# Products that nobody reads, placed in TensorE's order in two attentions

## The diff under test

A new helper, `keep_busy`, waits until the bank TURN_BANK has been read, and then issues products of two constant 128x128 float32 tiles into it, which no instruction reads. It is called in three places: 16 products after the first set's maxima are turned (in layer 3 after the work of the first token's row), 3 ahead of every later turn of maxima, in place of the wait that stood in `turn_max`, and at score steps at least two steps after the last turn, as many as the step has pieces and at least one. Counted over the plan of the kernel, that is 16 + 21 + 93 products in layer 2 and 16 + 21 + 58 in layer 3. What the kernel computes is the same.

```diff
+            def turn_read(use):
+
+                kind, k = use
                 if kind == "max":
                     pe.wait_ge(s("att_msplit"), a.after("msplit") + k + 1)
                 else:
                     pe.wait_ge(s(n + "_oread"), k + 1)
+
+            def turn_free(use):
+                if use in a.turn_before:
+                    turn_read(a.turn_before[use])
+
+            def keep_busy(use, count):
+
+                if use:
+                    turn_read(use)
+                for _ in range(count):
+                    pe.matmul(ps[:, TURN_BANK, 0:P], ident[:], ones[:], start=True, stop=True)
...
             def turn_max(i):
+                if i:
+                    keep_busy(a.turn_before["max", i], 3)
                 pe.wait_ge(s("att_neg"), a.after("neg") + i + 1)
-                turn_free(("max", i))
                 pe.transpose(ps[0:a.mrows, TURN_BANK, 0:P], negm[:, 0:a.mrows], ident[:]).then_inc(s("att_mturn"), 1)
...
+            keep_busy(("max", 0), 16)
+            turned, at = ("max", 0), -1
             for k, items in enumerate(a.rows_beside):
+                pieces = [x for x in items if x[0] == "piece"]
+                turns = [x for x in items if x[0] != "piece"]
+                if k >= at + 2 and k < a.nsteps:
+                    keep_busy(turned, max(1, len(pieces)))
+                if turns:
+                    turned, at = turns[-1], k
                 if k < a.nsteps:
                     scores(k)
```

## What the kernel has to compute

```python
# layer 2: causal attention with a slope per head
q, k, v = (to_heads(q), to_heads(k), to_heads(v))          # 16 heads of 8
scores = jnp.einsum('bhqd,bhkd->bhqk', q, k) * scale
scores = scores + alibi_bias(H, L)[None]
attn = jax.nn.softmax(scores, axis=-1)
ctx = jnp.einsum('bhqk,bhkd->bhqd', attn, v)
...
# layer 3: two attention maps, q and k turned by rotary tables
attn1 = jnp.einsum('bhid,bhjd->bhij', q1, k1) * scale
attn2 = jnp.einsum('bhid,bhjd->bhij', q2, k2) * scale
probs = jax.nn.softmax(attn1, axis=-1) - lam * jax.nn.softmax(attn2, axis=-1)
out = jnp.einsum('bhij,bhjd->bhid', probs, v)
```

## The kernel as it stood

| | before |
|---|---|
| device time, median of 3 | 680.28 us |
| the profiled execution | 682.06 us, span of its slowest core 680.3 us |
| spans of the 8 cores | 662.5 to 680.3 us |
| mean granted clock of the 8 cores | 0.790 to 0.815 |
| TensorE busy | 492.0 us (72%), 3060 instructions |
| VectorE busy | 405.5 us (60%) |
| ScalarE busy | 235.6 us (35%) |
| the chain that ended last | PE 48%, DVE 24%, issue 9%, ACT 8%, DMA 6% |

### One profiled run, no edit

How to read it: one execution, slowest core, us unless ns; L and a number is a source line. 1 busy time by engine, 2 the same in 40 slices (tenths; PEclk the granted TensorE clock), 3 DMA queues, 4 the chain that set the end, 5 groups by cost and what they waited for, 6 DMA issues and landing times.

```text
span 680.3 us, 8050 instructions; the slowest of 8 cores (662.5 to 680.3 us)
## 1 busy us (share of the span) xinstructions
PE 492.0 (72%) x3060; PEld 233.0 (34%) x3060; DVE 405.5 (60%) x849; ACT 235.6 (35%) x346; POOL 85.1 (13%) x132
## 2 busy tenths in 40 slices
PE   3924667569752888889888699999635477887774
PEld 2512333255321434333323444444211213333342
DVE  5897554644453887565640455455795288668603
ACT  3501332210120254445457222222232036446571
POOL 1021111100101122010110100000040111111300
PEclk9955677758885698786798799999767759669995
DMA  7300005616069200000000551000059900000000
GB/s 220 98 1 0 0 0 110 215 27 102 0 159 188 27 2 3 1 2 1 2 2 5 193 154 66 0 0 1 15 183 163 118 0 2 1 1 1 3 1 8
DMA packets 26188, 35.33 MB, mean 52 GB/s; under 512 B 5134, under 2 KB 19158, under 8 KB 25870
## 3 DMA queue, kind: packets, MB, share of 16 engines
q1 hardware_dynamic: 23078, 34.67, 21.4%
q0 software_dynamic: 3072, 0.16, 0.3%
HBM read 27.39 MB, written 7.27 MB: 51 GB/s over the span
## 4 chain that ended last, share of the span: by engine, by line
PE 48%; DVE 24%; issue 9%; ACT 8%; DMA 6%; POOL 3%; SPq 2%; POOLq 0%; ACTq 0%; DVEq 0%
PE ps L639 10%; DVE mcol L1204 7%; ACT work L1029 6%; PE ps L876 4%; PE ps L885 4%; PE ps L887 4%; PE ps L598 4%; PE ps L623 4%; PE ps L650 2%; DVE stats L1275 2%; DVE xn L1286 2%; DMA work<-gates 2%; PE ps L759 1%; POOL qs L471 1%; DMA ks<-kd 1%
## 5 line engine op out<-in xcount | busy, mean ns | idle before, releaser
L1204 DVE TENSOR_REDUCE mcol<-ps 128x2 f32<-128x1024 f32 (+3 forms) x160 | 165.6, 1061 | 74.0 <-PE ps L582 38.5
L1029 ACT ACTIVATE work<-ps 128x1024 f32<-128x1024 f32 (+3 forms) x160 | 137.2, 897 | 168.4 <-PE ps L623 97.5
L598 PE MATMUL ps<-ks,qs 48*128 48x512 bf16 (+4 forms) x320 | 67.7, 431 | 39.0 <-ACT work L1029 19.7
L639 PE MATMUL ps<-work 128*32 128x256 f32 (+3 forms) x896 | 90.9, 510 | 1.7 <-ACT work L1029 1.4
L471 POOL DMA_DIRECT2D qs<-mpart x96 | 49.4, 522 | 263.4 <-DVE mpart L1222 263.2
L623 PE MATMUL ps<-qs,ks 51*128 51x256 bf16 (+2 forms) x448 | 64.0, 342 | 24.4 <-DMA qs<-mpart 11.6
L1688 POOL TENSOR_TENSOR rstd<-var,mhalf 128x4 f32<-128x4 f32 (+1 forms) x21 | 21.7, 1033 | 274.4 <-DVE var L1281 227.2
L623 PEld LDWEIGHTS ps<-qs,ks 51*128 51x128 bf16 (+1 forms) x448 | 20.1, 102 | 89.5 <-issue 35.9
L679 PE MATMUL ps<-ident,xn 128*128 128x128 f32 x72 | 19.7, 432 | 30.4 <-DVE xn L1286 29.7
L1554 DVE TENSOR_TENSOR work<-work,ps 128x512 f32<-128x512 f32 x32 | 21.9, 686 | 32.6 <-PE ps L887 29.4
L582 PE MATMUL ps<-half 64*128 64x128 bf16 x512 | 40.2, 246 | 0.0
(11 more groups left out here) (256 smaller groups left out, 634.0 us busy)
## 6 DMA issues: line engine op xcount, KB each, us to landing
work<-gates SPq DMA_DIRECT2D x22, 256.0 KB, 6.4
work<-in_vpad SPq DMA_DIRECT2D x2, 2048.0 KB, 13.3
w<-in_w SPq DMA_DIRECT2D x1, 3072.0 KB, 24.7
kd<-work SPq DMA_DIRECT2D x6, 384.0 KB, 3.4
ks<-kd SPq DMA_DIRECT2D x4, 576.0 KB, 15.7
kd<-work SPq DMA_DIRECT2D x6, 256.0 KB, 3.5
work<-in_wmod SPq DMA_DIRECT2D x1, 1152.0 KB
work<-in_rope SPq DMA_DIRECT2D x1, 1024.0 KB, 4.9
```

The lines of the kernel that those rows point to most:

```text
L598: last = pe.matmul(ps[:, 2 * a.buffer[use] + half, 0:keys], q_stack(a, qt // a.otiles)[rows, at, qt % a.otiles * P:(qt % a.otiles + 1) * P ...
L639: last = pe.matmul(ps[row:row + STRIP, AV_BANK, f:a.qwidth], v[:, unit // a.maps, kt + j, sl], pslots[:, k % PSLOTS, sl % HALVES, j * a.qw ...
L1029: act.activation(pslots[:, k % PSLOTS, :, f:CH], ps[:, buffer:buffer + 2, f:CH], ACT.Exp).then_inc(s(n + "_exp"), 1)
L1204: dve.tensor_reduce(columns[:, i % 2, :, duo, qt % a.otiles, pc], ps[:, buffer:buffer + 2, 0:keys], AX.X, ALU.max).then_inc(s(n + "_mx"), 1)
```

## Forecast, written ahead of the run

The prediction took TensorE to bound the attentions at half clock and VectorE's maxima mostly at full clock. From 680 us, 30 recovered by the clock and 21 of exposed products gave 671, rounded to 670 us, 8 times in 10 between 653 and 690.

## On the chip

Slower: a run takes 3.8% more time than it did.

The changed kernel takes 703.97 us (median of 4, 701.49 to 708.83) against 679.27 us before: ratio 1.0379, 95% interval 1.0327 to 1.0431. It is slower by 24.7 us. Medians are over all runs of a kernel, while ratios and their intervals leave out slow runs, most of them runs in which the cores of one die were granted a lower clock; a difference of medians and a ratio can so differ a little.

A forecast was written before the change was run, and what follows sets the result against it.

The forecast's parts named there:

- The clock: Both attentions: if it stays high, 100 us at half clock hold some 90 us of products taking 45; about 30 us come off.
- The first waits: Two first waits, one of 10 us with TensorE working 0.47: the 32 products there end on nobody's path.
- The price of a product: Turns of maxima and score steps: 277 ns each from a transpose's row, 53 us for 193 products at full clock.
- The exposed share: The 193 products outside the first waits: 47 us of idle time swallows much, 40% exposed, 21 us.
- The sum: Whole kernel: 680 - 30 + 21 = 671, rounded to 670 us.
- The way to the other side: DVE-bound turns: clock still falls, products cost double, 25 to 30 us exposed against 12 recovered, about 695 us; slower by over 1%: 0.22.

## Looking back

### Why the prediction was wrong

**The outcome.** A faster kernel was forecast, 670 us with a range up to 690; the kernel became 24.7 us slower, 703.97 us. The main cause is the TensorE time of the products at score steps: with these 151 alone and none elsewhere the kernel took 698.38 us (ratio 1.0299), with the other 74 alone 678.33 us (1.0004), and with the waits of the helper and no product 683.33 us (1.0078).

**The clock (held).** I expected it to stay high and to give back about 30 us. It rose from 0.80 to 0.95 in the attention of layer 2 and from 0.80 to 0.88 in that of layer 3, as means of the cores. Two cores of one execution of the kernel with the 74 products alone, which ran the same instructions at 0.91 and 0.83, took 158.4 and 168.5 us for layer 2, 1.2 us for 0.01, and the difference is TensorE's busy time and not waiting; by that slope the rise of 0.154 + 0.082 is worth about 28 us. This is an estimate, over a range somewhat wider than the pairs that give the slope, and pairs of cores of the kernel before give 1.4 and 1.7 us for 0.01, so it may be more. The Trainium skill, TensorE: Matmul & The Clock Gate, What's actually happening, says of the gate's ratio that "K is binary", half rate or full; the trace agrees, with stretches at 0.50, stretches at 1.00, and values between only where a window holds both.

**The first waits (a small miss).** I had put the 32 products there at nothing. On the slowest core that holds: they ended 2.8 us (layer 2) and 3.0 us (layer 3) before the scores, which waited for a transfer. But on three of the cores in layer 2 and on six in layer 3 the scores follow right behind the products, without a wait. From the first turn of maxima to the first scores the mean of the 8 cores is 7.8 us before and 9.1 after in layer 2, 12.9 and 13.8 in layer 3: some 2 us in all. Five cores had needed 6.3 us in layer 2 before, which is less than the 1.5 us until the products start and the 5.3 to 6.5 us that the sixteen take.

**The price of a product (the first step that failed by much).** I took 277 ns from the row of a transposition, which I called of the same size and type, and so 53 us for the 193 products outside the first waits. A float32 product is two instructions, each with a load of 128 columns of weights (189 ns); the transposition is one, with a load of 16 or 8 columns (85 ns before). The 225 products held TensorE for 97.2 us, 0.43 us each, and 86.5 us outside the first waits. The profile before had a sign of it: the 40 products of 128x128 float32 that spread the gates stood there as 80 instructions, two for each (its group is busy 11.9 us, 0.30 us a product where they follow one another):

```profile
L822 PE MATMUL ps<-ident,route x80: 273/275/421, 147.0 to 397.3; 128*128 128x128 f32 x80
```

And the row's 277 ns is the duration of one instruction, which the next can overlap, not the time for which it holds the engine. The 0.43 us are a little high in the same way: a lone product's two instructions last 0.49 us together, and the next instruction starts 0.42 us after their start.

**The exposed share (the second).** I put it at 40%, arguing that 47 us of idle time would swallow much and that at the full clock VectorE mostly sets the pace. It is about 60 to 65%: the chain that ended last passes through the added products for 8% of 702.3 us, 56 of 86.5; with bf16 products of 512 columns in the same places, busy 78.2 us in place of 97.2 at the same clock, the kernel was 11.8 us shorter, 0.62 of the difference; and with 151 more of these at the steps, 32 us of them, it grew by 20 to 23 us. Nor has VectorE more of the chain at the higher clock: 22% where it had 24%, while TensorE's share rose from 48% to 53%. A product at a step stands behind the work that an exponential releases and ahead of the scores that ScalarE waits for, and in the late part of layer 2 the chain's rounds pass through it: 3.31 us from exponential to exponential, 0.42 of them the product.

**The sum again.** 680 - 28 from the clock + 54 of exposed products (86.5 x 0.62) is 706 us; measured 704. With the two wrong terms it had been 680 - 30 + 21. That it closes within 2 us is partly luck: neither the 28 nor the 54 is known that well, and the 2 us of the first waits are not in it.

**The way to the other side that I named** was that the clock would still fall, with about 695 us. It was not what happened: the clock held, and the kernel lost all the same.

**What stays open.** With the waits in place and no product the kernel took 683.33 us, 0.8% over before (0.2 to 1.4%), while the stages of its profiled execution are longer by 1.8 us and shorter by 0.8 us. Whether the waits cost anything in themselves is not settled, and at most they are a small part. What a held clock returns is an estimate too: no run holds the clock without adding work, so the 28 us rest on cores that differed in clock within one execution.

### What to carry to other kernels

Work that only keeps a clock up is paid on the path wherever it stands between a release and the work that somebody waits for, and what it returns is bounded by the share of time at the low clock: here, by estimate, 28 us returned and about 54 paid. Put such work where the engine waits for something long, keep it shorter than the shortest such wait (in the two first waits it was longer on several cores, and cost some 2 us), and compare at every other place the round's own length at both clocks with the filler's. Even the 74 products in the first waits and ahead of turns of maxima, which raised the clock of the two stages from 0.80 to 0.86, made nothing faster (ratio 1.0004): the groups ahead of the turns stood on the chain and about used up what the clock gave. Read a matmul's price from the union of its group divided by the calls, and count its instructions for each call; the duration of one instruction, or of a transposition, is another thing.

### What the runs showed of the hardware

- A float32 product of 128x128 by 128 columns is two TensorE instructions, each with a load that lasts about 189 ns; at the full clock the first of a group (here always behind a wait of the helper) costs 0.42 us in the chain and each further one 0.22 us. A bf16 product of 128x128 by 512 columns costs 0.32 us and then 0.22 us, with a load of 96 ns. What the first costs more is about the length of one weight load, in both types; that it is the load was not tested.
- Sixteen float32 products in a row, begun at half the clock, took 6.45 us, 0.40 us each. In the first 5 us the clock was 0.50 and 23 of the 32 instructions were under way, one in about 0.22 us; at the end it was 1.00, with 8 in 0.9 us, one in about 0.11 us. Weight loads and products both run without a gap, so that which of them sets the pace is not shown. From the timeline after (start us, us, engine, line), then, in a second view, windows of all engines (us; busy us and instructions of PE, PEld, DVE, ACT, POOL; clock; DMA share; GB/s):

```profile
211.44 6.25 PEld L584 LDWEIGHTS ps<-ones,ident 128*128 128x128 f32 x32 [1.44 <-DVE mpart L1240]
211.44 6.45 PE L584 MATMUL ps<-ones,ident 128*128 128x128 f32 x32 [1.25 <-DVE mpart L1240]
```

```profile
211.40:216.40 5.00, 4.96 (x23) 4.96 (x24) 0.00 (x0) 0.00 (x0) 3.31 (x6) 0.50 0.41 112
217.00:217.90 0.90, 0.88 (x8) 0.69 (x7) 0.00 (x0) 0.00 (x0) 0.00 (x0) 1.00 1.13 139
```

- A kernel's cores, with the same instructions, ran one stage at mean clocks of 0.83 to 0.91 in one execution and differed by 10 us in it. The time of one stage on one core so goes with how its clock happened to fall; what made it fall there was not looked for.
